# Three small products leave VectorE, items are split, and a product that waits for a bank's reading takes that bank

## The chip, the cores and the metric

One core of a Trainium2 chip runs the whole program. The metric is device time in microseconds (us), from the start of the program on the core to its end; lower is better. A profiled execution also gives a span, from the first instruction to the last.

## What is computed

Sixteen sequences x of 256 tokens with 128 features, each with a context of 64 tokens, go through two layers. Cut to what matters:

```python
# layer 0, 16 heads of 8
xn = x * rsqrt(mean(x*x) + 1e-6) * norm_w
q = xn @ Wq;  k, v = split(ctx @ Wkv)
lin = (phi(q @ Wqf) . (phi(k @ Wkf)^T v)) / (phi(q) . sum phi(k) + 1e-6)   # phi: Taylor features
kw, vw = split(xn @ Wwin)
win = softmax(mask_window(q kw^T / sqrt(8))) @ vw        # causal window of 64
x1 = x + concat(lin, win) @ Wout
# layer 1, 16 heads of 64, the keys are the 64 context tokens
q = rope(x1 @ Wq);  k = rope(ctx @ Wk);  v = ctx @ Wv
y = x1 + softmax(where(mask, q k^T / 8, -1e9)) v @ Wo
out = (y - mean(y)) * rsqrt(var(y) + 1e-3) * gamma + beta
```

All arrays are float32. The mask of the context marks which of its 64 tokens count.

## The kernel before

The unit of work is one of the 16 sequences (a batch), cut into two tiles of 128 tokens (j = 0, 1). Batches go through a pipeline of stages, one step apart: L loads x and the context and normalises (L.load, L.norm, L.xs); A makes q, k, v of layer 0 (A.xT, A.qk, A.enc, A.vw), splits q and k into bfloat16 parts (A.rest, A.mid, A.lo, A.elo), writes these stacks to scratch in HBM (A.w0 to A.w2) and reads them back in another layout (A.rd into qst, kst, qlin, klin); B is the attention of layer 0; C is layer 1. P is layer 1's keys and values, for two batches at once, so in even steps only; K holds what goes with them (K.m turns the mask bytes into mrow, K.vo copies vpair into vo); W is preparation in step 2. So 18 steps run, each with up to four batches in it. Steps 4 to 15 alternate between two lists, "even" and "odd"; steps 0 to 3, 16 and 17 have their own. The list of step 17 also holds the items of the last batch's C stage, written with a dash (C.q0').

The order within a step is written out by hand in ORDERS, as names with a tile number. Each of the five engines (PE is TensorE, DVE is VectorE, ACT is ScalarE, POOL is GpSimd, SP is SyncE, which issues every DMA) runs through the same list and issues its own part of each item, so one list sets the order of all queues, and an engine that waits holds all of its own later items.

TensorE writes its products into the 8 banks of one ring. An item named in RINGED (line 158) takes the next bank, n % 8 (method ring, line 194), and TensorE first waits until the bank's previous user, eight items back, has been read: `wait(pe, ring_drained[bank], fill - 1)`. `drained` waits for the reading of another item, for operands it left in SBUF.

The items that matter here, tile by tile:

- B.s0 to B.s3: scores of four heads each with the window, one row maximum of each by VectorE (line 990) into mx. B.m: TensorE transposes mx (line 629), ScalarE copies it (line 822), VectorE forms the rest (line 994, the tile mT, which shares its memory with feat), SyncE sends the two as rows into qst (line 478). B.t0 to B.t3: the transposed scores with the maxima taken off (lines 634, 638), exponential by ScalarE. B.lin0 to B.lin3, B.lpv: the linear attention. B.pv: probabilities times values. B.o: transposes of both (lines 662, 665). B.norm: a reciprocal (line 999), then comb (line 1003). B.cT: transpose of comb (line 670). B.op: times Wout (line 675), x1 by VectorE (line 1008). B.xT: transpose of x1 (line 679), split by VectorE into x1U and x1L (lines 870, 1015).
- C.q0 to C.q3: queries of layer 1 (lines 503 to 505), rope by ScalarE, VectorE and GpSimd; C.r0, C.r2 add on VectorE. C.s0, C.s1: scores (lines 702, 704), maximum (line 1044); C.d0, C.d1 subtract it (line 1051); C.e0, C.e1 exponential; C.n0, C.n1 sum (line 1058), reciprocal (line 1061), product on GpSimd (line 1143). C.p0, C.p1: transposes (line 711). C.y: times vo (line 719), then z, batch-norm statistics and veps on VectorE (lines 1065 to 1074), the power on GpSimd (line 1148). C.fin: zn on VectorE (line 1078), zg and yo on GpSimd, the output's DMA.
- P.k0, P.k1: keys (lines 503 to 505), rope by VectorE in three products (lines 896, 899), with tables coskm and sinkm that carry the mask and are made anew in every even step (lines 974, 975). P.t0, P.t1 transpose them; P.v0 to P.v3 are the values.
- L.norm: sums of squares by ScalarE (line 744), ms by VectorE (line 914), the power by GpSimd (line 1119).

Of the kernel before, what the change touches and what calls it, by code (L numbers as in the profile page):

```python
# [95 lines left out]
def items(text):  # L96
# [8 lines left out]
        A.vw:0 L.norm:0 L.xs:0 A.rd:0"""),
    2: items("""
        W.t0:0 A.xT:0 W.t1:0 W.k:0 W.q:0 W.m0:0 A.vw:0 A.qk:0 A.rest:0 A.mid:0 W.m1:0 W.m2:0 W.m3:0
        A.load:0 A.enc:0 A.emid:0 A.lo:0 P.v0:1 P.v1:1 P.v2:1 L.load:0 A.elo:0 B.s0:0 B.s1:0 B.s2:0 B.s3:0
        B.s0:1 B.s1:1 A.w1:0 B.m:0 B.s2:1 B.lin0:0 B.lin1:0 A.w0:0 B.s3:1 P.k0:0 A.w2:0 B.m:1 B.lin2:0
        B.lin3:0 B.t0:0 A.rd:0 B.t1:0 B.t2:0 L.norm:1 P.k1:0 B.t3:0 B.lpv:0 B.t0:1 B.t1:1 B.t2:1 B.t3:1  # L110
        B.pv:0 B.o:0 B.pv:1 B.norm:0 L.xs:1 B.cT:0 B.o:1 P.v3:1 B.norm:1 B.op:0 B.cT:1 P.t0:0 B.xT:0
        B.op:1 P.t1:0 B.xT:1 K.m:1 K.vo:1"""),
    3: items("""
        A.xT:0 C.q0:0 C.q1:0 A.load:0 C.r0:0 K.vo:1 A.enc:0 A.emid:0 B.s0:0 B.s1:0 A.qk:0 L.load:0 B.s2:0
        B.s3:0 A.rest:0 B.s0:1 C.q2:0 B.lin0:0 A.mid:0 C.s0:0 B.m:0 C.r2:0 K.m:1 B.lin1:0 C.d0:0 B.s1:1
        B.s2:1 B.lin2:0 C.q3:0 A.vw:0 A.w0:0 C.e0:0 B.s3:1 B.t0:0 B.t1:0 C.n0:0 A.w1:0 A.elo:0 B.t2:0
        B.m:1 A.lo:0 A.w2:0 B.t3:0 B.lin3:0 C.s1:0 C.d1:0 C.p0:0 C.e1:0 C.n1:0 B.pv:0 L.norm:1 B.lpv:0
        C.s0:1 B.t0:1 B.t1:1 B.t2:1 B.o:0 B.t3:1 B.norm:0 C.d0:1 C.p1:0 C.s1:1 B.cT:0 C.d1:1 C.e0:1
        C.e1:1 B.pv:1 C.n0:1 C.n1:1 L.xs:1 C.y:0 A.rd:0 B.op:0 B.o:1 C.p0:1 C.p1:1 B.norm:1 B.cT:1
        B.xT:0 C.fin:0 C.y:1 B.op:1 B.xT:1 C.fin:1"""),  # L120
# [17 lines left out]
    16: items("""  # L138
        A.xT:0 B.s0:0 B.s1:0 B.s2:0 B.s3:0 C.q0:0 A.qk:0 A.rest:0 A.load:0 C.q1:0 A.enc:0 P.v0:1 B.s0:1
        B.lin0:0 B.s1:1 C.r0:0 B.s2:1 A.mid:0 B.m:0 B.lin1:0 A.w0:0 A.emid:0 B.s3:1 C.q2:0 P.v1:1 C.s0:0  # L140
        A.elo:0 C.r2:0 B.m:1 B.lin2:0 B.lin3:0 K.m:1 P.v2:1 P.v3:1 A.lo:0 C.d0:0 C.q3:0 B.lpv:0 C.e0:0
        B.t0:0 B.t1:0 A.w2:0 C.n0:0 B.t2:0 B.t3:0 B.t0:1 B.t1:1 P.k0:0 C.s1:0 B.t2:1 K.vo:1 B.t3:1
        C.d1:0 C.e1:0 C.n1:0 B.pv:0 B.pv:1 B.o:0 B.norm:0 A.w1:0 C.p0:0 C.s0:1 B.cT:0 B.o:1 C.p1:0
        B.norm:1 C.d0:1 C.s1:1 B.op:0 C.e0:1 B.cT:1 C.d1:1 C.e1:1 C.n0:1 C.n1:1 A.rd:0 A.vw:0 P.k1:0
        B.op:1 C.y:0 B.xT:0 C.p0:1 C.p1:1 C.fin:0 B.xT:1 P.t0:0 C.y:1 C.fin:1 P.t1:0"""),
# [1089 lines left out]
```

## Time and profile before

| | before |
|---|---|
| median of 3 runs | 602.8 us |
| lowest, highest | 596.18, 603.39 us |
| the profiled execution, its time | 598.1 us |
| the profiled execution, its span | 596.3 us |
| TensorE busy | 536.6 us (90%), 6349 products |
| VectorE busy | 482.0 us (81%), 1118 instructions |
| ScalarE busy | 406.5 us (68%) |
| GpSimd busy | 275.1 us (46%) |
| mean share of DMA over the span | 58% |
| mean granted clock of TensorE | 0.989 |

Busy shares are means over the whole span, the start and the end included; "idle" in a row is the time in which an engine had nothing to run just before the instruction named, and the arrow names who ended it. The ends of TensorE's products are modelled, so gaps below about 0.2 us between them can stay unseen.

### The profile page before, as it was taken

How to read it: one execution, taken by the hardware profiler on the slowest of the kernel's cores; microseconds unless marked ns; L12 is line 12 of the kernel's file. 1: busy time of each engine (PE TensorE's matmuls, PEld its weight loads, DVE VectorE, ACT ScalarE, POOL GpSimd, SP SyncE). 2: the span in 40 equal slices, each digit the busy share in tenths (PEclk: the TensorE clock that was granted, in tenths of full speed). 3: DMA queues.
4: the chain of work that ended last, by engine and by line, in shares of the span. 5: the costliest groups of instructions: out<-in, count | busy, mean ns of one | idle time of the engine just before them, and what ended most of it. 6: DMA issues, size and time to landing. Idle time of an engine off the chain costs nothing.

```text
span 596.3 us, 17205 instructions
## 1 busy us (share of the span) xinstructions
PE 536.6 (90%) x6349; PEld 450.8 (76%) x6349; DVE 482.0 (81%) x1118; ACT 406.5 (68%) x953; POOL 275.1 (46%) x305
## 2 busy tenths in 40 slices
...
GB/s 204 148 110 141 99 105 74 84 112 141 123 51 113 115 121 78 83 111 140 121 56 112 116 119 80 83 111 135 133 48 95 133 115 94 95 114 19 27 4 15
DMA packets 151129, 59.27 MB, mean 99 GB/s; under 512 B 83334, under 2 KB 148614, under 8 KB 151046
## 3 DMA queue, kind: packets, MB, share of 16 engines
...
## 4 chain that ended last, share of the span: by engine, by line
PE 68%; DVE 16%; issue 7%; ACT 4%; DMA 2%; SPq 1%; POOL 1%; DVEq 0%; POOLq 0%; ACTq 0%
PE ring L719 9%; PE ring L704 8%; PE ring L648 5%; PE ring L503 4%; PE ring L610 4%; PE ring L613 4%; PE ring L505 4%; PE ring L634 4%; PE ring L504 3%; PE ring L638 3%; DVE mx L990 3%; PE ring L711 3%; PE ring L656 2%; PE ring L702 2%; PE ring L670 2%
## 5 line engine op out<-in xcount | busy, mean ns | idle before, releaser
L1143 POOL TENSOR_TENSOR pex<-pex,rsum 128x512 f32<-128x512 f32 x64 | 66.6, 1051 | 134.8 <-DVE rsum L1061 134.5
L1133 POOL TENSOR_TENSOR qs<-qs,sinT 128x512 f32<-128x512 f32 x60 | 76.4, 1288 | 68.8 <-ACT qs L851 68.8
L851 ACT COPY qs<-ring 64x512 f32<-64x512 f32 x128 | 74.3, 581 | 40.1 <-PE ring L505 34.2
L990 DVE TENSOR_REDUCE mx<-ring 128x4 f32<-128x512 f32 x128 | 80.7, 673 | 0.3 <-PE ring L613 0.3
L827 ACT ACTIVATE pt<-ring 128x512 f32<-128x512 f32 x128 | 69.3, 594 | 4.0 <-PE ring L638 2.4
L704 PEld LDWEIGHTS ring<-kbd,qT 128*128 128x128 f32 x512 | 68.9, 196 | 2.3
L860 ACT COPY pT<-ring 128x512 f32<-128x512 f32 x64 | 36.9, 586 | 48.3 <-PE ring L711 48.1
L704 PE MATMUL ring<-kbd,qT 128*128 128x128 f32 x512 | 69.0, 279 | 0.0
L719 PE MATMUL ring<-vo,pT 128*128 128x128 f32 x512 | 63.8, 278 | 2.6 <-ACT pT L860 2.2
L719 PEld LDWEIGHTS ring<-vo,pT 128*128 128x128 f32 x512 | 59.7, 192 | 5.2 <-issue 4.4
L856 ACT ACTIVATE pex<-pex 128x512 f32<-128x512 f32 x64 | 39.7, 631 | 24.8 <-DVE pex L1051 24.8
L1044 DVE TENSOR_REDUCE mx<-ring 128x8 f32<-128x512 f32 x64 | 43.7, 682 | 11.5 <-PE ring L704 11.5
L638 PEld LDWEIGHTS ring<-qst,kst 114*128 114x128 bf16 x512 | 39.5, 97 | 15.8
L613 PEld LDWEIGHTS ring<-kst,qst 112*128 112x128 bf16 x512 | 39.5, 97 | 15.7
L1058 DVE TENSOR_REDUCE lsum<-pex 128x8 f32<-128x512 f32 x64 | 42.8, 669 | 9.7 <-ACT pex L856 9.7
L634 PE MATMUL ring<-ident_b,window 128*128 128x512 bf16 x128 | 48.8, 381 | 1.9 <-DMA qst<-feat 1.9
L638 PE MATMUL ring<-qst,kst 114*128 114x128 bf16 x512 | 49.6, 218 | 0.0
L613 PE MATMUL ring<-kst,qst 112*128 112x128 bf16 x512 | 49.5, 218 | 0.0
L610 PE MATMUL ring<-window,ident_b 128*128 128x512 bf16 x128 | 48.9, 382 | 0.7 <-DVE pex L1051 0.7
L1023 DVE TENSOR_TENSOR qT<-ring,cosT 128x512 f32<-128x512 f32 x64 | 42.9, 677 | 5.3 <-ACT qs L851 4.2
L1137 POOL TENSOR_TENSOR qT<-qT,qs 128x512 f32<-128x512 f32 x30 | 44.0, 1467 | 4.5 <-DVE qT L1023 0.4
L1051 DVE TENSOR_TENSOR pex<-ring,mx 128x512 f32<-128x512 f32 x64 | 44.0, 687 | 1.5
...
## 6 DMA issues: line engine op xcount, KB each, us to landing
...
```

Source lines behind the costliest of these rows:

```text
L610: mm(r, ident_b[:, :], window[:, j, :, :].broadcast_to([128, 4, 128]), start=True, stop=False)
L613: last = mm(r[:, 128 * k:128 * k + 128], qst[p][0:KS, h, j, :, :].rearrange("r e t -> r (e t)"), kst[p][0:KS, h, 128 * j:128 * j + 128], s ...
L634: mm(r, window[:, j, 0, :], ident_b[:, :].rearrange("k (a t) -> k a t", a=1).broadcast_to([128, 4, 128]), start=True, stop=False)
L638: last = mm(r[:, 128 * k:128 * k + 128], kst[p][0:KT, h, 128 * j:128 * j + 128], qst[p][0:KT, h, j, :, :].rearrange("r e t -> r (e t)"), s ...
L704: last = mm(r[:, 128 * k:128 * k + 128], qT[:, 4 * i + k, 128 * j:128 * j + 128], kbd[p][:, 4 * i + k, :], start=False, stop=k == 3)
L719: last = mm(r[:, 0:128], pT[:, k // 4, k % 4, :], vo[p][:, k, :], start=k == 0, stop=k == PAIRS - 1)
L827: nc.scalar.activation(pt[:, j, 4 * g:4 * g + 4, :].rearrange("r h t -> r (h t)"), r, ACT.Exp, scale=float(HD0) ** -0.5).then_inc(ring_dra ...
L851: last = cp(qs[64 * e:64 * e + 64, n % 2, :], r[64 - 64 * e:128 - 64 * e, :])
L990: v.tensor_reduce(out=mx[:, j, 4 * g:4 * g + 4], in_=r.rearrange("t (h r) -> t h r", r=128), axis=AX.X, op=ALU.max).then_inc(ring_drained[ ...
L1051: v.tensor_tensor(out=pex[:, i, :].rearrange("t (h s) -> t h s", s=S), in0=ring[:, bank, :].rearrange("t (h s) -> t h s", s=S), in1=top, o ...
L1133: g.tensor_tensor(out=part, in0=part, in1=sin, op=ALU.mult).then_inc(c_qp, 1)
L1143: g.tensor_tensor(out=pex[:, i, :].rearrange("t (h s) -> t h s", s=S), in0=pex[:, i, :].rearrange("t (h s) -> t h s", s=S), in1=rs, op=ALU ...
```

## The change

1. VectorE is made lighter in three places. The tables coskm and sinkm go; the rope of P.k multiplies by the mask column in the same instruction (scalar_tensor_tensor in place of tensor_tensor). ms of L.norm and mrow of K.m are computed by GpSimd. SyncE's A.load now waits for the rope's result (k_kr) before it overwrites the mask column.
2. Items are split, so that other items can stand between their parts: B.norm into B.norm and B.comb, B.xT into B.xT and B.xL, C.n into C.n and C.v, C.y into C.y, C.st, C.mv and C.ve.
3. Banks are given out by a rule: an item in BEHIND takes the bank of the item it waits for, if nobody has used that bank since; any other takes the bank whose last use lies furthest back.
4. Waits that others imply are left out, on TensorE, ScalarE and VectorE.
5. All lists of ORDERS are new.

The diff's core (the lists of steps 0 to 3, 16 and 17 are left out):

```diff
     "even": items("""
-        A.xT:0 B.s0:0 B.s1:0 B.s2:0 B.s3:0 C.q0:0 C.q1:0 B.s0:1 C.r0:0 A.enc:0 B.s1:1 B.m:0 B.lin0:0
-        B.s2:1 A.qk:0 A.rest:0 C.q2:0 L.load:0 C.q3:0 P.v0:1 P.v1:1 B.lin1:0 B.lin2:0 B.s3:1 B.lin3:0 A.w0:0
-        C.r2:0 C.s0:0 B.t0:0 C.d0:0 B.m:1 A.emid:0 B.t1:0 A.load:0 B.t2:0 B.t3:0 A.elo:0 C.s1:0 C.d1:0
-        A.mid:0 B.lpv:0 A.w1:0 C.e0:0 A.lo:0 C.e1:0 C.n0:0 C.n1:0 B.pv:0 P.k0:0 B.t0:1 B.t1:1 B.t2:1
-        B.o:0 L.norm:1 A.w2:0 A.rd:0 B.t3:1 C.p0:0 C.s0:1 K.m:1 B.norm:0 C.d0:1 C.p1:0 C.s1:1 C.e0:1
-        B.pv:1 B.cT:0 P.v2:1 B.o:1 C.d1:1 C.n0:1 C.e1:1 C.n1:1 C.y:0 B.norm:1 B.op:0 C.p0:1 C.fin:0
-        L.xs:1 P.k1:0 C.p1:1 A.vw:0 B.cT:1 B.xT:0 P.t0:0 C.y:1 B.op:1 P.v3:1 C.fin:1 K.vo:1 P.t1:0
-        B.xT:1"""),
+        A.xT:0 B.s0:0 B.s1:0 B.s2:0 K.m:1 B.s3:0 C.q0:0 C.q1:0 P.v0:1 P.v1:1 B.lin0:0 B.s0:1 C.r0:0
+        A.enc:0 A.qk:0 A.rest:0 B.lin1:0 B.s1:1 B.m:0 A.load:0 B.s2:1 B.s3:1 B.lin2:0 B.lin3:0 C.q2:0 C.r2:0
+        C.q3:0 B.lpv:0 A.mid:0 B.m:1 A.emid:0 C.s0:0 A.lo:0 C.d0:0 B.t0:0 B.t1:0 A.w0:0 P.k0:0 A.elo:0
+        P.v2:1 C.e0:0 C.n0:0 C.v0:0 P.v3:1 B.t2:0 C.s1:0 B.t3:0 C.d1:0 C.e1:0 C.n1:0 B.t0:1 C.v1:0
+        B.t1:1 A.w2:0 B.t2:1 A.w1:0 B.pv:0 P.k1:0 C.p0:0 C.s0:1 C.d0:1 B.o:0 B.norm:0 C.p1:0 C.s1:1
+        C.d1:1 B.comb:0 C.e0:1 B.t3:1 C.n0:1 C.e1:1 C.v0:1 C.n1:1 C.v1:1 C.y:0 C.st:0 B.cT:0 B.pv:1
+        L.load:0 K.vo:1 B.op:0 L.norm:1 B.o:1 B.norm:1 C.p0:1 C.p1:1 A.vw:0 C.mv:0 C.ve:0 A.rd:0 B.comb:1
+        B.xT:0 C.fin:0 B.cT:1 C.y:1 C.st:1 B.op:1 L.xs:1 P.t0:0 P.t1:0 C.mv:1 B.xL:0 C.ve:1 B.xT:1
+        B.xL:1 C.fin:1"""),
     "odd": items("""
-        K.vo:1 K.m:1 B.s0:0 B.s1:0 B.s2:0 B.s3:0 A.xT:0 C.q0:0 C.q1:0 C.r0:0 B.lin0:0 B.m:0 B.s0:1
-        L.load:0 B.s1:1 B.s2:1 B.s3:1 A.enc:0 B.lin1:0 C.q2:0 A.qk:0 A.rest:0 A.w0:0 C.q3:0 B.lin2:0 B.m:1
-        B.lin3:0 A.emid:0 C.s0:0 B.t0:0 B.t1:0 A.elo:0 C.d0:0 C.r2:0 A.mid:0 C.e0:0 B.t2:0 B.t3:0 A.lo:0
-        C.n0:0 B.lpv:0 C.s1:0 C.d1:0 A.load:0 B.t0:1 C.e1:0 C.n1:0 B.t1:1 L.norm:1 B.pv:0 C.p0:0 C.s0:1
-        B.t2:1 B.t3:1 B.o:0 C.d0:1 A.w1:0 B.norm:0 C.p1:0 C.e0:1 C.s1:1 C.d1:1 C.n0:1 A.w2:0 B.cT:0
-        C.e1:1 B.pv:1 C.n1:1 C.y:0 B.o:1 B.norm:1 B.op:0 C.p0:1 C.p1:1 A.rd:0 C.fin:0 B.cT:1 L.xs:1
-        C.y:1 B.op:1 B.xT:0 A.vw:0 B.xT:1 C.fin:1"""),
+        A.xT:0 B.s0:0 B.s1:0 B.s2:0 C.q0:0 B.s3:0 C.q1:0 C.r0:0 B.s0:1 A.enc:0 A.qk:0 B.m:0 K.vo:1
+        A.rest:0 B.lin0:0 L.load:0 C.q2:0 B.s1:1 B.s2:1 A.w0:0 B.lin1:0 C.q3:0 A.emid:0 B.lin2:0 B.s3:1 B.lin3:0
+        A.mid:0 C.s0:0 K.m:1 B.t0:0 A.w1:0 C.r2:0 B.t1:0 C.d0:0 B.m:1 B.t2:0 B.t3:0 A.vw:0 C.e0:0
+        A.elo:0 A.lo:0 A.w2:0 C.s1:0 C.d1:0 C.n0:0 C.e1:0 A.load:0 B.lpv:0 B.pv:0 B.t0:1 B.t1:1 C.v0:0
+        C.n1:0 B.t2:1 B.t3:1 C.v1:0 L.norm:1 B.o:0 B.norm:0 B.comb:0 C.p0:0 C.s0:1 C.d0:1 C.p1:0 A.rd:0
+        C.s1:1 C.d1:1 C.e0:1 B.cT:0 B.pv:1 C.n0:1 C.v0:1 C.e1:1 B.op:0 C.n1:1 C.v1:1 B.o:1 B.norm:1
+        B.comb:1 C.y:0 C.st:0 C.p0:1 C.mv:0 B.cT:1 C.p1:1 B.xT:0 C.ve:0 B.xL:0 C.fin:0 L.xs:1 B.op:1
+        C.y:1 C.st:1 C.mv:1 C.ve:1 B.xT:1 B.xL:1 C.fin:1"""),
...
+BEHIND = {"B.m": "B.s3", "B.lpv": "B.lin3", "B.pv": "B.t3", "B.cT": "B.o", "B.op": "B.cT", "B.xT": "B.op", "C.y": "C.p1"}
...
+    def bank_for(self, name, j):
+
+        ahead = (BEHIND.get(name.rstrip("'"), "") + name[len(name.rstrip("'")):], j)
+        if ahead in self.place and self.user[self.place[ahead][0]] == (self.number, ahead):
+            bank = self.place[ahead][0]
+        else:
+            bank = min(range(NRING), key=lambda n: self.used[n])
+        self.turn += 1
+        self.used[bank] = self.turn
+        self.fills[bank] += 1
+        self.user[bank] = (self.number, (name, j))
+        return bank, self.fills[bank]
...
                     if name == "B.m":
-                        for g in range(4):
-                            drained(pe, ring_drained, st, f"B.s{g}", j, own=bank)
+                        drained(pe, ring_drained, st, "B.s3", j, own=bank)
...
-                v.tensor_tensor(out=pairs(dst_a), in0=pairs(src), in1=cos.broadcast_to([128, 4, 2 * HD1]), op=ALU.mult)
+                v.scalar_tensor_tensor(out=pairs(dst_a), in0=pairs(src), scalar=mcol[:, :], in1=cos.broadcast_to([128, 4, 2 * HD1]),
+                                       op0=ALU.mult, op1=ALU.mult)
...
-                    if name == "L.norm":
-                        dve.wait_ge(a_ssq, b.at(2, 2))
-                        v.tensor_scalar(ms[:, :], ssq[:, :], 1.0 / D, 1e-6, ALU.mult, ALU.add).then_inc(a_ms, 1)
...
-                            v.tensor_scalar(coskm[:, :], cosk[:, :], mcol[:, :], None, ALU.mult).then_inc(k_cos, 1)
-                            v.tensor_scalar(sinkm[:, :], sink[:, :], mcol[:, :], None, ALU.mult).then_inc(k_cos, 1)
-                            dve.wait_ge(k_cos, b.same(2, 2))
...
-                    if name == "K.m":
-                        dve.wait_ge(in_m[p], b.same(32, 32))
-                        v.tensor_scalar(mrow[p][0:3, :], mrow_u[p][:, :], -1.0, big3[:, :], ALU.add, ALU.mult).then_inc(k_mrow, 1)
...
                     if name == "L.norm":
+                        pool.wait_ge(a_ssq, b.at(2, 2))
+                        g.tensor_scalar(ms[:, :], ssq[:, :], 1.0 / D, 1e-6, ALU.mult, ALU.add).then_inc(a_ms, 1)
...
+                    if name == "K.m":
+                        pool.wait_ge(in_m[p], b.same(32, 32))
+                        g.tensor_scalar(mrow[p][0:3, :], mrow_u[p][:, :], -1.0, big3[:, :], ALU.add, ALU.mult).then_inc(k_mrow, 1)
```

In step 2 the list now begins with W.t0, W.t1, A.xT, W.m0, W.m1 (before: W.t0, A.xT, W.t1); in step 17 C.q0', C.r0' and C.q1' now stand ahead of C.y:0.

## Rows read from the trace of the kernel before

**Rows 1.** The head of the page.
```profile
span 596.3 us, 17205 instructions
```

**Rows 2.** Busy time by stretch: start, even part, end; columns name the engines.
```profile
0.00:72.00 72.00, 47.47 (x429) 36.62 (x429) 40.05 (x91) 35.83 (x93) 19.23 (x32) 0.98 0.77 145
72.00:541.00 469.00, 450.00 (x5503) 380.42 (x5503) 402.49 (x943) 344.77 (x812) 233.61 (x249) 1.00 0.62 102
541.00:596.30 55.30, 39.10 (x422) 33.73 (x419) 39.44 (x86) 25.94 (x49) 22.23 (x26) 0.91 0.07 16
```

**Rows 3.** Waits of the whole span: us in total, times, longest us.
```profile
PE ring L526 <- ACT xs L750: 16.9, 2, 8.6
```

**Rows 4.** Waits of TensorE from 100 to 540 us.
```profile
PE ring L629 <- DVE mx L990: 3.4, 6, 0.6
PE ring L679 <- DVE x L1008: 3.1, 6, 0.7
PE ring L711 <- DVE kb L899: 3.0, 6, 0.7
PE ring L503 <- DVE feat L994: 2.4, 6, 0.4
PE ring L670 <- DVE comb L1003: 1.9, 6, 0.4
```

**Rows 5.** Timeline of TensorE: start, length, line, tiles [idle before <- releaser].
```profile
209.53 0.27 PE L629 MATMUL ring<-ident,mx 128*16 128x128 f32 x1 [0.56 <-DVE mx L990]
...
215.25 0.38 PE L634 MATMUL ring<-ident_b,window 128*128 128x512 bf16 x1
...
236.71 0.27 PE L629 MATMUL ring<-ident,mx 128*16 128x128 f32 x1
...
243.29 0.38 PE L634 MATMUL ring<-ident_b,window 128*128 128x512 bf16 x1
...
266.21 0.38 PE L610 MATMUL ring<-window,ident_b 128*128 128x512 bf16 x1
```

**Rows 6.** Timeline of VectorE, even step.
```profile
239.80 0.27 DVE L994 TENSOR_TENSOR feat<-ring,feat 16x128 bf16<-16x128 f32 x1
...
250.96 1.08 DVE L975 TENSOR_SCALAR sinkm<-sink,mcol 128x128 f32<-128x128 f32 x1
```

**Rows 7.** Timeline of SyncE, and landings of line 478 (209 to 216) and 468.
```profile
240.09 1.89 SPq L478 DMA_DIRECT2D qst<-feat  x2
...
DMA to landing us min/median/max: 2.2/2.4/2.5
...
255.54 2.95 SPq L468 DMA_DIRECT2D kst<-stack  x1
...
DMA to landing us min/median/max: 8.7/8.7/8.7
```

**Rows 8.** Groups of VectorE by line: busy us, mean ns | idle before, releaser.
```profile
L896 DVE TENSOR_TENSOR ka<-ring,coskm 128x512 f32<-128x512 f32 x16 | 11.0, 685 | 0.3
...
L1078 DVE TENSOR_SCALAR zn<-z,mv,rstd 128x128 f32<-128x128 f32 x32 | 10.9, 341 | 4.8 <-POOL rstd L1148 4.8
...
L1065 DVE TENSOR_TENSOR z<-ring,x 128x128 f32<-128x128 f32 x32 | 9.3, 290 | 26.9 <-PE ring L719 26.8
...
L984 DVE TENSOR_SCALAR mrow<-mrow_u,big 3x64 bf16<-3x64 uint8 x16 | 7.2, 448 | 0.0
L975 DVE TENSOR_SCALAR sinkm<-sink,mcol 128x128 f32<-128x128 f32 x8 | 7.0, 876 | 0.0
...
L914 DVE TENSOR_SCALAR ms<-ssq 128x2 f32<-128x2 f32 x16 | 6.7, 422 | 9.8 <-ACT junk L744 9.8
...
L974 DVE TENSOR_SCALAR coskm<-cosk,mcol 128x128 f32<-128x128 f32 x8 | 3.8, 476 | 1.0 <-DMA mrow_u<-in_mask_BxS_bf 1.0
```

**Rows 9.** GpSimd: its group of line 1148, and its timeline from 231 us.
```profile
L1148 POOL TENSOR_TENSOR rstd<-veps,minus_half 128x1 f32<-128x1 f32 x32 | 17.8, 556 | 31.4 <-DVE veps L1074 31.3
...
249.91 2.05 POOL L1143 TENSOR_TENSOR pex<-pex,rsum 128x512 f32<-128x512 f32 x2 [5.12 <-DVE rsum L1061]
```

More of the change, by code:

```diff
@@ L109 @@
[L109 to L112, printed above, removed]
-    3: items("""
[L114 to L120, printed above, removed]
@@ L138 @@
-    16: items("""
[L139 to L145, printed above, removed]
@@ new lines @@
+    16: items("""
+        A.xT:0 B.s0:0 B.s1:0 C.q0:0 A.load:0 C.q1:0 B.s2:0 B.s3:0 C.r0:0 A.enc:0 B.lin0:0 P.v0:1 A.qk:0
+        A.rest:0 B.lin1:0 A.emid:0 B.s0:1 B.s1:1 P.v1:1 B.s2:1 A.w0:0 B.s3:1 B.lin2:0 A.mid:0 A.vw:0 C.s0:0
+        B.m:0 A.elo:0 C.d0:0 B.m:1 A.lo:0 A.w2:0 C.q2:0 C.q3:0 A.w1:0 P.k0:0 C.r2:0 P.v2:1 P.k1:0
+        A.rd:0 B.lin3:0 B.t0:0 B.t1:0 B.t2:0 C.e0:0 C.n0:0 C.v0:0 B.t3:0 B.lpv:0 C.s1:0 C.d1:0 B.pv:0
+        C.e1:0 C.n1:0 C.v1:0 B.t0:1 B.t1:1 B.o:0 B.t2:1 C.p0:0 C.s0:1 B.norm:0 B.t3:1 C.d0:1 C.e0:1
+        C.p1:0 B.comb:0 C.s1:1 B.pv:1 C.d1:1 C.n0:1 C.v0:1 C.e1:1 C.n1:1 C.v1:1 P.t0:0 B.cT:0 C.y:0
+        C.st:0 B.o:1 B.norm:1 B.op:0 C.p0:1 B.comb:1 C.p1:1 K.m:1 B.xT:0 B.cT:1 P.v3:1 K.vo:1 B.xL:0
+        C.mv:0 B.op:1 C.ve:0 C.fin:0 C.y:1 B.xT:1 C.st:1 B.xL:1 C.mv:1 P.t1:0 C.ve:1 C.fin:1"""),
@@ L184, in __init__ @@
         self.items = [x for x in self.items if stage_of(*self.own(x[0])) is not None]
-        ringed = [x for x in self.items if x[0].rstrip("'") in RINGED]
-        self.start = last.end if last is not None else 0
-        self.end = self.start + len(ringed)
-        self.place = {x: self.start + n for n, x in enumerate(ringed)}
+        self.turn = last.turn if last is not None else 0
+        self.used = list(last.used) if last is not None else [0] * NRING
+        self.fills = list(last.fills) if last is not None else [0] * NRING
+        self.user = list(last.user) if last is not None else [None] * NRING
+        self.place = {}
+        for x in self.items:
+            if x[0].rstrip("'") in RINGED:
+                self.place[x] = self.bank_for(*x)
+    def bank_for(self, name, j):
[9 more added lines that the diff above has]
+        return bank, self.fills[bank]
     def own(self, name):
@@ L194, in ring @@
     def ring(self, name, j):
-        n = self.host.place[name + self.mark, j]
-        return n % NRING, n // NRING + 1
+        return self.host.place[name + self.mark, j]
 STAGES = 4
@@ L641, in emit @@
                     if name == "B.pv":
-                        for n in range(4):
-                            drained(pe, ring_drained, st, f"B.t{n}", j, own=bank)
+                        drained(pe, ring_drained, st, "B.t3", j, own=bank)
                         for n, e, o in itertools.product(range(2), range(2), range(2)):
@@ L651, in emit @@
                     if name == "B.lpv":
-                        for i in range(4):
-                            drained(pe, ring_drained, st, f"B.lin{i}", j, own=bank)
+                        drained(pe, ring_drained, st, "B.lin3", j, own=bank)
                         for k in range(PAIRS):
```

101 lines of the change are left out of this document (59 added, 42 removed).

## The prediction, made before the changed kernel was seen

> **What bounds the kernel now.** I read the page's head first, then the busy time by stretch, the waits of TensorE, the timelines of TensorE, VectorE and SyncE over one pair of steps, and the groups by line. The profiled execution spans 596.3 us and took 598.1 us, so 1.8 us lie around the span [rows 1]. The work is a chain of 18 steps; from 72 to 541 us fourteen of them run evenly, 469/14 = 33.5 us each. There TensorE is busy 450.0 of 469.0 us, VectorE 402.5, ScalarE 344.8, GpSimd 233.6 [rows 2]. TensorE is the bound, and 19.0 us of idle time is all that a better order can take out of the even part. The start (0 to 72) holds 24.5 us of TensorE idle time, the end (541 to 596.3) 16.2 us [rows 2]: there latencies rule, two waits, 16.9 us together, for the first two batches' xs alone [rows 3].
>
> Who ends TensorE's idle time in the even part? From 100 to 540 us five waits recur once in each pair of steps, six times each, and all end with VectorE: 3.4 us for the row maxima (B.m after B.s3), 3.1 us for x1 (B.xT after B.op), 3.0 us for a bank that the rope of P.k still reads, 2.4 us for a bank that B.m's subtraction (feat) still holds, 1.9 us for comb (B.cT) [rows 4]. Sum 13.8 us. Two of the five, 5.4 us, are pure waits for a bank; the other three, 8.4 us, are a product placed too soon behind VectorE's long queue. So a lighter VectorE counts here although it isn't the busiest: it is late where its load peaks. For example, TensorE transposes the maxima at 236.71 but VectorE gets to the subtraction only at 239.80 [rows 5, 6].
>
> **The change, part by part.** (1) coskm and sinkm go: 8 each of 476 and 876 ns, together 10.8 us [rows 8]. Their real worth is less even: sinkm took 1.08 us from 250.96 while GpSimd's product ran from 249.91 [rows 6, 9]; it stood on the chain before the rope whose bank TensorE then waited for. In their place the rope's three products become scalar_tensor_tensor, 48 instructions. The trace has none. Lower bound: no dearer (the tensor_tensor of 128x512 takes 685 ns). Upper bound: a pointer scalar costs what it seems to in zn beside z, 341 against 290 ns, 51 ns each, 48 x 0.05 = 2.4 us [rows 8]. A gain is excluded by the same number of elements. I take 1 us; net 9.8 us less on VectorE. (2) ms (16 of 422 ns) and mrow (16 of 448 ns) move to GpSimd: 13.9 us off VectorE [rows 8]. On GpSimd no such operation stands; nearest are its 128x1 power with 556 ns (upper) and nothing below zero cost (lower); 32 x 0.556 = 17.8 us at most on an engine with half its time free [rows 2, 9]. Behind ms in GpSimd's queue stand rstd, rstd1 and the normalising product of pex; ms waits for ScalarE's sums, but rstd behind it waited for the same sums before, so nothing new is blocked. mrow waits for mask bytes loaded a step before: covered; without that cover a step would lose the load's flight of some 2.4 us [rows 7]. Together VectorE loses 23.7 of 482 us, a load of 82% instead of 86% in the even part.
>
> A sentence beside this: the Trainium skill (GPSIMD Engine Reference, the table of specifications) says the SBUF interfaces are shared with VectorE, with contention for VectorE instructions in a two-port mode or with two SBUF inputs. The sinkm row agrees: 1.08 us for 128x128 beside a GpSimd product. By that rule 17.8 us more of GpSimd work would slow other VectorE products on SBUF, and the sum would be up to a few us poorer.
>
> (3) Splitting: reciprocal, batch-norm and x1L pieces become items of their own (B.comb, B.xL, C.v, C.st, C.mv, C.ve). No instruction is added; other work fills the time in which VectorE waited for its own result. It is hidden under TensorE's work in the even part and helps only at the end. (4) Waits go from the queues of TensorE, VectorE and ScalarE: no row prices them; lower bound 0, upper bound the time that TensorE lost with no releaser. I take 0.
>
> (5) Banks. Before, an item waits for the user eight items back. Now B.m, B.lpv, B.pv, B.cT, B.op, B.xT and C.y take the bank of the item whose reading they wait for anyway, and the rest take the one left longest. Replayed over one pair of steps: of 110 items 24 keep a bank, and the TensorE work between two users of a bank grows only from 4.0 to 4.25 us in the median, so the rule by itself is worth little. For the two waits: P.k0's bank is used again after 4.4 us of TensorE work instead of 3.8, and its rope has 1.35 us less ahead of it (coskm, sinkm); the bank of B.m:0 in odd steps after 3.0 instead of 3.2, but B.m:0 stands 1.6 us of TensorE work later in the step, with only 0.4 us more of VectorE's work ahead. Both should go: 5.4 us.
>
> (6) The order of every step is new. What it does for the three queue waits, counted in TensorE work (items at their spacing in the timeline: B.s and B.t 0.45, C.s 1.11, C.q 0.70, B.pv 1.03, B.lpv 0.98, C.y 1.9 us), in odd steps, where they stand: B.xT:1 came 0.6 us behind B.op:1 and now has C.y:1 between, 1.9 us; B.cT:1 came 1.4 us behind B.o:1, now 2.4; but B.m:1 came 3.2 us behind B.s3:1 and now comes 2.3 us behind it, less cover against a lighter queue. I expect the first two to go (5.0 us) and the third to halve (1.7 of 3.4): 6.7 us.
>
> (7) What is late next. The maxima return by DMA: B.m, ScalarE's copy, VectorE's subtraction, two DMAs into qst, then B.t0. At present the subtraction starts at 239.80, the two DMA instructions at 240.09 last 1.89 us, each lands 2.2 to 2.5 us after issue, and B.t0 starts at 243.29: just in time, 6.6 us after B.m [rows 5 to 7]. In the new order the TensorE work between B.m:0 and B.t0:0 is 5.0 us in even steps (6.6 before) and 4.8 in odd (6.5); for tile 1 in odd steps 4.5 against 5.2 before (209.53 to 215.25 with the idle time). Part of the shorter distance is harmless, since B.m now stands later (8.0 instead of 5.2 us of work into the even step) and VectorE is less behind there. I charge 0.1 to 0.2 us for each of the 28 returns in the even part, 4 us. Second, SyncE's queue: in even steps K.vo (two copies of vo) now stands ahead of A.rd. The last part of kst was issued at 255.54 and landed 8.7 us later, at 264.2; B.s0 of the next step started at 266.21, 2.0 us of margin [rows 5, 7]. The copies go partly into the gap in which A.rd waits for the stacks to land. I charge 0.
>
> **The sum.** Even part: 5.4 + 6.7 gained, 4 given back: 8 us. Start: ms no longer stands behind VectorE's clearing of the stacks, and W.t1 goes ahead of A.xT into an 8.5 us hole [rows 3]: 1.5 us. End: 16.2 us idle, in which the splits and an earlier C.q0' help: 1.5 us. Together 11 us: 598.1 - 11 = 587 us by the profiled execution. The shown runs have a median of 602.8, 4.7 us above it, range 596.2 to 603.4. I set the forecast midway between 587 and 602.8 - 11 = 592: 590 us.
>
> **Rivals.** A. As summed, 583 to 596 us; chance 0.50. B. The idle time only moves: TensorE's waits are replaced by others of the same kind, because a queue of 86% load becomes one of 82% and the items' latencies stay; 596 to 603 us; chance 0.24. For it: the five waits are but 0.4 to 0.8 us each, smaller than what one misplaced item costs. C. More is gained: gaps under 0.17 us are hidden in modelled ends, the start and end shrink by 5 us; 19 x 0.7 + 5 = 18 us, 575 to 583 us; chance 0.12. D. The other side: the maxima return too late. B.t0 then waits in every step for both tiles; the distance shrank by up to 1.7 us. Without the 4 us charged for it above, 15 us are gained; so it takes (12 + 15)/28 = 1.0 us at each of 28 returns to be 2% slower than 602.8, and 1.2 us would give 602.8 - 15 + 34 = 622 us. Against it: VectorE is less behind at B.m. Chance 0.14, 604 to 624 us, with its middle at 616. That A.rd's data are late is part of B: two copies of 256 KB ahead can cost at most some 3 us, less the 2.0 of margin, 7 times.
>
> **How the numbers follow.** A measurement of this kernel can tell about 2% (12 us, 590.7) from no change. Faster by over 2%: C and six tenths of A, 0.42. Slower by over 2% (above 614.9): D's greater part, 0.10. Within: 0.48. The range 577 to 605 leaves out the far end of C and most of D, 2 in 10; A's own range is 583 to 596.
>
> **What would show it.** Right: VectorE's busy time near 460 us; no rows for a wait of TensorE on kb or feat; TensorE idle between 72 and 541 us about 11 instead of 19 us. Wrong: a new wait of B.t0's product (the line with ident_b, window) for the DMA qst<-feat, or of B.s0's (window, ident_b) for kst; GpSimd's ms or mrow over 0.6 us; the rope's products over 0.75 us for 128x512.

## The result, and the profile after

The changed kernel takes 605.61 us, median of 20 runs (600.76 to 613.34), the one before 601.02 us in as many runs beside it (596.18 to 604.07). The ratio is 1.0072, 95% interval 1.0044 to 1.01: slower by 0.7%, with faster by 2% forecast. Three of the 20 runs of the changed kernel, 611.3 to 613.3 us, fell in a slower state; they are in the median and the range, but not in the ratio. The profiled execution took 605.3 us and spans 603.5 us, 7.2 more than before [rows 1].

The head of the page after, and its part 4, the chain that ended last, by engine:
```profile
span 603.5 us, 16263 instructions
...
PE 542.5 (90%) x6349; PEld 453.1 (75%) x6349; DVE 473.2 (78%) x1070; ACT 405.5 (67%) x953; POOL 282.5 (47%) x337
...
PE 32%; DVE 28%; SPq 11%; issue 10%; DMA 10%; ACT 5%; POOL 3%; DVEq 0%; POOLq 0%; ACTq 0%
```
A fifth of the chain is now SyncE's issuing and the DMA transfers. Before it was 3%.

The even part can be compared best between two points of the same work: from the A.xT of step 4 to that of step 16, with 4730 products in it (one record more or less). Busy time there (columns as in [rows 2]), before:
```profile
97.23:500.54 403.31, 387.60 (x4730) 328.38 (x4729) 348.32 (x816) 298.00 (x706) 205.35 (x217) 1.00 0.62 104
```
and after:
```profile
94.65:505.68 411.03, 391.79 (x4731) 328.59 (x4729) 342.02 (x781) 298.22 (x708) 210.26 (x242) 1.00 0.63 103
```
The stretch became 7.7 us longer. TensorE's idle time grew from 15.7 to 19.2 us, though VectorE's load fell by 6.3 us. There is a second loss that no wait shows: the same products count as busy for 391.8 us instead of 387.6, 4.2 us more, at the same granted clock of 1.00. The ends of matmuls are modelled, and a start that is late by 0.1 or 0.2 us still falls inside the modelled length of the product before it. Such a gap is counted as busy.

The waits of TensorE from 100 to 540 us, beside [rows 4]:
```profile
PE ring L657 <- DMA qst<-feat: 7.9, 6, 1.9
PE ring L634 <- DMA kst<-stack: 3.6, 4, 1.4
PE ring L723 <- DVE qT L1050: 2.7, 7, 0.6
PE ring L527 <- DVE rest L946: 1.2, 6, 0.2
PE ring L686 <- ACT oT L849: 1.2, 6, 0.2
PE ring L696 <- ACT combT L859: 1.1, 6, 0.2
PE ring L647 <- DVE mx L997: 0.8, 4, 0.2
```
Of the five waits of [rows 4], 13.8 us, only 0.8 us for the maxima are left. In their place B.t0 (L657) waits for the maxima's return by DMA and B.s0 (L634) for the stacked keys, 11.5 us together, and then come small ones (0.8 us more, in four single waits, stand below these rows). This is one of the late returns, in an odd step, for tile 1; first the timeline of TensorE:
```profile
210.56 0.28 PE L652 MATMUL ring<-ident,mx 128*16 128x128 f32 x1
...
214.67 1.08 PE L670 MATMUL ring<-pt,vw 128*32 128x64 f32 x64
217.63 0.38 PE L657 MATMUL ring<-ident_b,window 128*128 128x512 bf16 x1 [1.88 <-DMA qst<-feat]
```
then that of VectorE:
```profile
211.03 1.45 DVE L1050 TENSOR_TENSOR qT<-qT,qs 128x512 f32<-128x512 f32 x1
212.40 0.68 DVE L1061 TENSOR_TENSOR pex<-ring,mx 128x512 f32<-128x512 f32 x1
213.00 0.27 DVE L1001 TENSOR_TENSOR feat<-ring,feat 16x128 bf16<-16x128 f32 x1
```
that of GpSimd:
```profile
210.66 1.27 POOL L1157 TENSOR_TENSOR qT<-qT,qs 128x512 f32<-128x512 f32 x1
211.92 0.74 POOL L1139 TENSOR_SCALAR mrow<-mrow_u,big 3x64 bf16<-3x64 uint8 x1
```
and that of SyncE, with the landings of line 502 between 205 and 219 us:
```profile
212.65 1.08 SPq L419 DMA_DIRECT2D stack<-mid  x2
214.09 2.11 SPq L502 DMA_DIRECT2D qst<-feat  x2
```
```profile
DMA to landing us min/median/max: 1.7/2.2/3.1
```
The same return before: B.m at 209.53, B.t0 at 215.25 [rows 5], 5.7 us. Now it takes 7.1 us, from 210.56 to 217.63. The subtraction stands behind C.r's combination (1.45 us) and a softmax subtraction, the transfer starts 3.5 us after B.m, and it lands up to 3.1 us after its issue, where 2.5 was the most before [rows 7]. TensorE's work between the two ends at 215.75. So it is both: the new list puts B.t0 closer, and the way back became longer.

Why C.r's combination takes 1.45 us can be read in the groups of VectorE by line:
```profile
L1061 DVE TENSOR_TENSOR pex<-ring,mx 128x512 f32<-128x512 f32 x64 | 43.9, 687 | 1.5
L1050 DVE TENSOR_TENSOR qT<-qT,qs 128x512 f32<-128x512 f32 x32 | 43.4, 1358 | 4.5 <-POOL qs L1153 4.4
...
L950 DVE TENSOR_TENSOR lo<-rest,mid 128x512 bf16<-128x512 f32 x16 | 13.9, 869 | 0.7 <-ACT mid L778 0.7
L917 DVE SCALAR_TENSOR_TENSOR kb<-ring,mcol,sink 128x256 f32<-128x256 f32 x32 | 13.8, 474 | 0.0
...
L913 DVE SCALAR_TENSOR_TENSOR ka<-ring,mcol,cosk 128x512 f32<-128x512 f32 x16 | 11.6, 724 | 0.5 <-PE ring L529 0.5
```
It needs 1358 ns in the mean, twice the 687 ns of a subtraction of the same shape that reads PSUM; with the old lists (below) it needs 865 ns. The timelines show where the time goes. GpSimd's product of the other half of qT had begun first, at 210.66, and ended at 211.93; VectorE's sum ended 0.55 us after that, at 212.48. In the whole trace 34 such sums stand: each of the 29 that began at least 0.09 us behind a GpSimd product of 128x512 ended 0.55 us after that product, and the five others took 682 to 694 ns. So VectorE stood for the rest of GpSimd's product and then did its own work. In the groups of GpSimd, these are the two instructions that moved there:
```profile
L1139 POOL TENSOR_SCALAR mrow<-mrow_u,big 3x64 bf16<-3x64 uint8 x16 | 9.3, 582 | 0.8 <-DMA mrow_u<-in_mask_BxS_bf 0.8
L1133 POOL TENSOR_SCALAR ms<-ssq 128x2 f32<-128x2 f32 x16 | 3.2, 201 | 46.7 <-ACT junk L765 46.1
```

### The profile page after: what moved, and what is told of

The parts are those of the page before. It is cut to its first block, busy times and chain, and to the rows that moved or that the text cites. A ratio compares the mean times of both kernels' runs of the same rounds, so it can differ in the third digit from the quotient of the medians.

```text
span 603.5 us, 16263 instructions
## 1 busy us (share of the span) xinstructions
PE 542.5 (90%) x6349; PEld 453.1 (75%) x6349; DVE 473.2 (78%) x1070; ACT 405.5 (67%) x953; POOL 282.5 (47%) x337
## 4 chain that ended last, share of the span: by engine, by line
PE 32%; DVE 28%; SPq 11%; issue 10%; DMA 10%; ACT 5%; POOL 3%; DVEq 0%; POOLq 0%; ACTq 0%
DVE mx L997 8%; PE ring L740 7%; DMA kst<-stack 6%; SPq L419 4%; DVE qT L1034 3%; DVE qT L1050 3%; DMA qst<-feat 3%; PE ring L725 3%; PE ring L732 3%; PE ring L670 3%; PE ring L696 3%; SPq L458 2%; ACT qs L868 2%; PE ring L657 2%; PE ring L661 2%
## 5 line engine op out<-in xcount | busy, mean ns | idle before, releaser
L1163 POOL TENSOR_TENSOR pex<-pex,rsum 128x512 f32<-128x512 f32 x64 | 66.2, 1048 | 100.4 <-DVE rsum L1074 100.4
L1153 POOL TENSOR_TENSOR qs<-qs,sinT 128x512 f32<-128x512 f32 x60 | 76.6, 1292 | 66.6 <-ACT qs L868 66.6
L740 PE MATMUL ring<-vo,pT 128*128 128x128 f32 x512 | 66.2, 284 | 0.7 <-ACT pT L877 0.7
L740 PEld LDWEIGHTS ring<-vo,pT 128*128 128x128 f32 x512 | 62.0, 198 | 2.1 <-ACT pT L877 2.0
L657 PE MATMUL ring<-ident_b,window 128*128 128x512 bf16 x128 | 48.8, 381 | 9.3 <-DMA qst<-feat 9.2
L634 PE MATMUL ring<-window,ident_b 128*128 128x512 bf16 x128 | 49.0, 383 | 3.9 <-DMA kst<-stack 3.6
L1050 DVE TENSOR_TENSOR qT<-qT,qs 128x512 f32<-128x512 f32 x32 | 43.4, 1358 | 4.5 <-POOL qs L1153 4.4
L1157 POOL TENSOR_TENSOR qT<-qT,qs 128x512 f32<-128x512 f32 x30 | 39.8, 1327 | 11.8 <-DVE qT L1034 9.2
```

The source lines that it names most:

```text
L657: mm(r, window[:, j, 0, :], ident_b[:, :].rearrange("k (a t) -> k a t", a=1).broadcast_to([128, 4, 128]), start=True, stop=False)
L740: last = mm(r[:, 0:128], pT[:, k // 4, k % 4, :], vo[p][:, k, :], start=k == 0, stop=k == PAIRS - 1)
L1050: v.tensor_tensor(out=qT[:, 2 * n:2 * n + 2, :], in0=qT[:, 2 * n:2 * n + 2, :], in1=part, op=ALU.add).then_inc(c_qr[0], 1)
L1153: g.tensor_tensor(out=part, in0=part, in1=sin, op=ALU.mult).then_inc(c_qp, 1)
L1163: g.tensor_tensor(out=pex[:, i, :].rearrange("t (h s) -> t h s", s=S), in0=pex[:, i, :].rearrange("t (h s) -> t h s", s=S), in1=rs, op=ALU ...
```

## The experiments

Fourteen kernels were run. "After" is the changed kernel; a pair is the time from one A.xT of an even step to the next, as the timeline of TensorE shows it, from step 4 on.

| kernel | ratio to before | 95% interval | median us | span us | pairs us |
|---|---|---|---|---|---|
| before | 1 | | 601.0 | 596.3 | 67.1 to 67.4 |
| after | 1.0072 | 1.0044 to 1.01 | 605.6 | 603.5 | 67.6 to 69.9 |
| e1_w1_behind_bm | 1.0066 | 1.0041 to 1.009 | 605.2 | 605.9 | 67.0 to 75.0 |
| e2_vo_behind_read | 1.0022 | 0.9998 to 1.0047 | 602.7 | 599.9 | 67.0 to 70.5 |
| e3_both | 0.9987 | 0.9959 to 1.0014 | 599.8 | 598.6 | 66.2 to 70.7 |
| e4_light_only | 0.9873 | 0.9846 to 0.99 | 593.9 | 590.9 | 66.4 to 66.6 |
| e5_banks_only | 0.9963 | 0.9933 to 0.9993 | 599.3 | 594.5 | 66.8 to 67.1 |
| e6_new_order_old_banks | 1.0119 | 1.0067 to 1.017 | 608.1 | 605.5 | 67.1 to 70.9 |
| e7_old_lists | 0.9821 | 0.9779 to 0.9862 | 591.5 | 589.6 | 66.0 |
| e8_old_lists_old_banks | 0.9882 | 0.984 to 0.9923 | 593.9 | 592.6 | 66.2 |
| e10_new_start | 0.9804 | 0.9775 to 0.9834 | 589.1 | 586.7 | 66.0 to 67.5 |
| e11_new_end | 0.9859 | 0.9823 to 0.9895 | 593.1 | 589.6 | 66.0 |
| e12_new_odd | 0.9919 | 0.9889 to 0.9948 | 597.1 | 595.2 | 64.7 to 68.0 |
| e13_new_even | 1.0087 | 1.006 to 1.0114 | 606.2 | 604.1 | 67.8 to 69.7 |
| e14_new_even_vo | 1.0046 | 1.0014 to 1.0079 | 603.7 | 603.5 | 67.8 to 68.6 |
| e15_new_odd_w1 | 0.988 | 0.9831 to 0.9928 | 592.7 | 590.5 | 64.2 to 67.6 |

**The two late copies: e1, e2, e3.** The kernel after, with one item or both moved down in a list. Both items make SyncE issue copies ahead of the late ones.
```diff
 odd list (e1, e3)
-... B.t0:0 A.w1:0 C.r2:0 B.t1:0 C.d0:0 B.m:1 B.t2:0 ...
+... B.t0:0 C.r2:0 B.t1:0 C.d0:0 B.m:1 A.w1:0 B.t2:0 ...
 even list (e2, e3)
-... L.load:0 K.vo:1 B.op:0 ... C.ve:0 A.rd:0 B.comb:1 ...
+... L.load:0 B.op:0 ... C.ve:0 A.rd:0 K.vo:1 B.comb:1 ...
```


> The changed kernel with A.w1:0 of odd steps behind B.m:1 instead of ahead of it; only SyncE issues anything for A.w1, so no compute engine's order changes. Theory 1 (SyncE's queue): the shifted maxima of tile 1 leave late and land late because two stack copies are issued ahead of them; then the six waits of B.t0 for qst<-feat, 7.9 us between 100 and 540 us, fall to under 3 us, and the span falls by about 5 us, to ratio 0.999 of the kernel before. Theory 2 (the compute order): ScalarE's copy and VectorE's subtraction come late whatever SyncE does; then the waits stay above 6 us and the time stays at ratio 1.007.

> The changed kernel with K.vo:1 of even steps behind A.rd:0 instead of ahead of it; only SyncE is touched. Theory 1: kst lands about 1.2 us earlier (SyncE's two instructions for vo), and the waits of B.s0 for kst<-stack in odd steps, 3.6 us in four places, go; span about 3 us shorter, ratio 1.002. Theory 2 (SyncE's place does not matter, since the copies are bounded by the landing of the stacks): no change, ratio 1.007.

> Both moves of the two runs before together. Theory 1: the two gains add, 8 to 10 us off the changed kernel, ratio 0.991 to 0.994 of the kernel before. Theory 2: no change, 1.007. If one late transfer hid the other, the sum is larger than the two alone.

The waits of TensorE from 100 to 540 us in e1:
```profile
PE ring L634 <- DMA kst<-stack: 8.8, 5, 2.6
PE ring L657 <- DMA qst<-feat: 3.5, 4, 1.2
```
in e2:
```profile
PE ring L657 <- DMA qst<-feat: 8.1, 6, 2.0
...
PE ring L634 <- DMA kst<-stack: 1.6, 3, 1.1
```
and in e3:
```profile
PE ring L657 <- DMA qst<-feat: 3.8, 5, 1.3
PE ring L634 <- DMA kst<-stack: 3.4, 2, 1.8
```
In e1 4.4 of the 7.9 us for qst<-feat go, and 5.2 us for kst<-stack come. SyncE has one queue, and the copies that A.w1 issues into the stack are what the next kst is read from: sent later, they let kst come later. That is read from the order of the items; e15 below, with the same move, shows the same exchange. The expected 0.999 did not come. e1's profiled execution also lost some 3 us in which TensorE ran at the lower clock (last section). In e2 2.0 us of the wait for kst go; the intervals of its ratio and of after's just touch. Both moves take 11.5 us of late copies down to 7.2 and the time down by 0.85%, to that of before and no further; 0.991 to 0.994 had been expected. In e3 the stretch of 4730 products takes 406.7 us, with 393.5 busy and 13.2 idle: the idle time is below that of before, and the time called busy 5.9 us above it. The queue's order was a cause, then, but not the one that eats what a lighter VectorE brings.

**One part alone: e4, e5.** e4 is the kernel before with what the prediction numbers (1) and (2) only: the rope by scalar_tensor_tensor with mcol, no coskm and sinkm, ms and mrow on GpSimd. e5 is the kernel before with the rule for banks only (`Step.__init__` and `bank_for` of after, the waits and lists as they were).
```diff
 e4, in before.py
-                            v.tensor_scalar(coskm[:, :], cosk[:, :], mcol[:, :], None, ALU.mult).then_inc(k_cos, 1)
-                            v.tensor_scalar(sinkm[:, :], sink[:, :], mcol[:, :], None, ALU.mult).then_inc(k_cos, 1)
 e5, in before.py
-        n = self.host.place[name + self.mark, j]
-        return n % NRING, n // NRING + 1
+        return self.host.place[name + self.mark, j]
```


> The kernel before with part 1 of the change alone: the rope multiplies by the mask column, ms and mrow on GpSimd; old lists, old banks, old items. If VectorE's load is what ends TensorE's waits, VectorE's busy time falls by about 20 us, the five waits of 13.8 us between 100 and 540 us fall to about 9, ratio 0.992. If the waits come from latency and place alone, they stay within 2 us and the ratio is 0.998 to 1.0. If the moved work slows GpSimd's and VectorE's products on SBUF, the ratio is above 1.

> The kernel before with the new bank rule alone: old lists, old items, VectorE as before. If the rule is worth little (the median work between two users of a bank grows by 6%), only the two waits for a bank, on kb and on feat, 5.4 us between 100 and 540 us, go: ratio 0.991 to 1.0. If giving up the strict rotation takes room from the other items, new waits for a reading appear on TensorE and the ratio is above 1.002.

The lighter VectorE alone is worth 1.3%, more than anything else in the change. VectorE's busy time fell from 482.0 to 463.9 us, 18.1 less (some 20 expected), though the new instructions on GpSimd are there, and C.r's combination stayed at 885 ns (905 before): moving work to GpSimd did not slow it. The waits of TensorE from 100 to 540 us in e4:
```profile
PE ring L628 <- DVE mx L980: 4.3, 7, 0.9
PE ring L678 <- DVE x L998: 3.0, 6, 0.5
PE ring L502 <- DVE feat L984: 1.9, 6, 0.3
```
The waits for kb and comb of [rows 4] (3.0 and 1.9 us) are gone without a new list and without the rule for banks; those for mx and x (3.0 us) and the bank wait for feat (1.9 us) stay, 9.2 us together, and 1.6 us for pT came. The banks alone give 0.4%, and in e5 the bank waits for kb and feat stay at 2.7 us each. What ended the wait for kb is the rope's lighter queue, not the choice of bank.

**The order against the rest: e6, e7, e8.** e6 is after with banks in strict rotation. e7 is after with the lists of before, each new item right behind the one that it was split from. e8 is e7 with the rotation.
```diff
 e6 and e8, in bank_for
-        if ahead in self.place and self.user[self.place[ahead][0]] == (self.number, ahead):
-            bank = self.place[ahead][0]
-        else:
-            bank = min(range(NRING), key=lambda n: self.used[n])
+        bank = self.turn % NRING
 e7 and e8, the lists of before with the new items put in, for example
-        B.xT:1"""),
+        B.xT:1 B.xL:1"""),
```


> The changed kernel with the banks in strict rotation, all else as changed. Theory that the new lists lean on the rule: new waits for a reading, ratio 1.012 or more against the kernel before. Rival, the rule is nearly free of effect here too: 1.005 to 1.009, as the changed kernel's 1.007.

> The changed kernel with the lists of the kernel before; each new item stands right behind the one it was split from, so that every engine's order is that of before; light VectorE, the bank rule and the waits left out stay. Theory 1, the lists are all that costs: it is at least as fast as the light kernel alone (0.987), 0.980 to 0.988, and has no waits of TensorE for kst or qst<-feat. Rival, the bank rule or the waits left out share in the loss: 0.992 or more.

> As the run before, with the banks in strict rotation. Against the light kernel alone it adds only that waits are left out: if these are free, 0.985 to 0.989, the same as that kernel within its interval; if each costs its engine some time, below 0.984. Against the run before it prices the bank rule: 0.002 to 0.008 higher if the rule takes the waits on kb and feat away, level if the lighter VectorE has taken them already.

e7 is the run that decides. All of the change but its new lists gives 0.9821; with them it is 1.0072. The new order costs some 2.5%; every other part that was measured is a gain or nothing. The waits of TensorE from 100 to 540 us in e7, and the stretch from step 4's A.xT to step 16's:
```profile
PE ring L646 <- DVE mx L991: 3.6, 7, 0.8
PE ring L717 <- issue: 2.3, 6, 0.4
PE ring L734 <- ACT pT L871: 2.1, 6, 0.3
PE ring L521 <- DVE feat L995: 1.9, 6, 0.3
PE ring L694 <- DVE x L1012: 1.9, 6, 0.3
```
```profile
98.97:495.16 396.19, 385.18 (x4730) 327.81 (x4730) 332.36 (x779) 297.57 (x705) 210.28 (x241) 1.00 0.63 106
```
No wait for a DMA is among them, and the six pairs take 66.0 us each. Against this stretch after needs 14.8 us more: 8.2 of it is idle time of TensorE (11.0 here), and 6.6 is time called busy for the same products. In the groups of VectorE of e7, the two groups that had grown in after are back at 865 and 686 ns (lo<-rest,mid), the scalar_tensor_tensor is not cheaper:
```profile
L1044 DVE TENSOR_TENSOR qT<-qT,qs 128x512 f32<-128x512 f32 x32 | 27.7, 865 | 0.0
L907 DVE SCALAR_TENSOR_TENSOR ka<-ring,mcol,cosk 128x512 f32<-128x512 f32 x16 | 11.9, 746 | 3.4 <-PE ring L523 3.1 <-DMA mrow_u<-in_mask_BxS_bf 0.2
```
With banks in rotation e8 is at 0.9882 and e6 at 1.0119. In both pairs the rule for banks comes out some 0.5% ahead, as in e5 by itself, though the intervals of each pair overlap. Splits and waits left out are worth nothing that shows: e8 (0.9882) against e4 (0.9873).

**Which list: e10 to e13.** e7 with one set of the new lists at a time: those of steps 1 to 3, those of 16 and 17, the odd one, the even one.
```diff
 e13 (in e12 the same for "odd", in e10 for 1, 2 and 3, in e11 for 16 and 17)
     "even": items("""
-        A.xT:0 B.s0:0 B.s1:0 B.s2:0 B.s3:0 C.q0:0 C.q1:0 B.s0:1 C.r0:0 ...
+        A.xT:0 B.s0:0 B.s1:0 B.s2:0 K.m:1 B.s3:0 C.q0:0 C.q1:0 P.v0:1 ...
```


> The kernel with the old lists (ratio 0.982) and the new lists of steps 1, 2 and 3 alone. The changed kernel stood at the A.xT of step 4 at 94.7 us, the kernel before at 97.2, the kernel with old lists at 99.0. If the start's gain is real and lasts, the A.xT of step 4 comes at 95 us and the ratio is 0.974 to 0.978. If it is paid back in the first even steps (they enter with other distances), the ratio stays at 0.982.

> The kernel with the old lists and the new lists of steps 16 and 17 alone. From the A.xT of step 16 to the end the changed kernel took 97.8 us, that of old lists 94.4 us. If the lists cost this, the ratio is 0.986 to 0.989; if it was the half clock under the last C.y alone, it stays at 0.980 to 0.984.

> The kernel with the old lists and the new odd list alone. Theory 1, the loss in the even part is late transfers: the waits of B.t0 for qst<-feat return, some 1.3 us in each of six odd steps, no wait for kst (the even list issues the reads that odd steps wait for): ratio 0.993 to 1.0. Theory 2, it is spread over many short gaps on TensorE in both lists: ratio 0.988 to 0.992 with no single wait above 0.5 us.

> The kernel with the old lists and the new even list alone. Theory 1: the waits of B.s0 in odd steps for kst return, some 0.6 us in each, but shorter, since the old odd list starts with C items behind B.s; no waits for qst<-feat: ratio 0.986 to 0.992. Theory 2: spread short gaps, C.r waits beside GpSimd's product (its mean goes from 0.87 to above 1.1 us): 0.988 to 0.994 without any kst wait.

Against e7's 0.9821, the new start can't be told from nothing (0.9804, where 0.974 to 0.978 had been expected if its gain lasts), nor by its ratio the new end (0.9859). The traces say more: e10's step 4 begins 4.2 us earlier than e7's, and its first pair gives 1.5 us of it back; from step 16's A.xT to the end e11 takes 97.9 us and e7 94.4, and of the 3.5 us some 1.7 are the last C.y at half pace (3.79 against 2.05 us). The odd list costs 1.0%, the size that the short gaps were to have, but with the late copy of the other theory; the even one costs 2.7%, more than either theory gave. These don't add up: 3.7% for the two alone, 2.5% for all four lists together. Items of one batch cross from an even step into the next odd one, so a new list beside an old one is a third order. The waits in e12 and e13:
```profile
PE ring L652 <- DMA qst<-feat: 9.2, 6, 2.2
```
```profile
PE ring L629 <- DMA kst<-stack: 4.6, 4, 1.7
```
Each list has its own late copy. e10 has the lowest median of the study, 589.1 us; its interval overlaps that of e7.

**Late copies or short gaps: e14, e15.** e13 with K.vo:1 behind A.rd:0 (the move of e2), and e12 with A.w1:0 behind B.m:1 (that of e1). No product moves.

> The kernel after with the old lists and the new list of even steps (1.0087 of before, 606.2 us), and in that list K.vo:1 moved behind A.rd:0. Theory S (late copies): the 4.6 us that TensorE waited there for kst<-stack in 100 to 540 go, and with them what followed on the other engines; the time falls by 7 us or more, to 599 us or less, ratio 0.997 or below. Theory G (the order itself, by many short gaps between products and copies): the best pair of steps of that kernel had no such wait and still took 67.8 us for 66.0 of the old lists, so some 1.8 us in each of 7 pairs stay, 12.6 us over the 589.6 of the old lists; the time falls by 4.6 us at most, to about 602 us, ratio 1.001 to 1.004, and the pairs come out at 67.5 to 68.2 us.

> The kernel after with the old lists and the new list of odd steps (0.9919 of before, 597.1 us), and in that list A.w1:0 moved behind B.m:1, so that SyncE issues qst<-feat before the copies of A.w1. Theory S (late copies): of the 9.2 us that TensorE waited for qst<-feat in 100 to 540 five or more go, and the time with them: 592 us or less, ratio 0.985 or below, near the old lists' 0.9821. Theory G (the order itself): the waits shrink but the pairs stay at 66.7 to 68 us, and the time at 595 to 598 us, ratio 0.989 to 0.993.

The wait for kst in e14, and its stretch from step 4's A.xT to step 16's:
```profile
PE ring L629 <- DMA kst<-stack: 1.0, 2, 0.6
```
```profile
99.21:507.64 408.43, 394.60 (x4729) 327.10 (x4729) 338.69 (x779) 300.16 (x705) 208.58 (x241) 1.00 0.63 103
```
The late copy is nearly gone, yet the pairs stay at 67.8 to 68.6 us against 66.0, and the ratio is 1.0046. The stretch is 12.2 us longer than e7's. Only 2.8 us of that is idle time of TensorE (13.8 against 11.0); 9.4 us is time called busy for the same products (394.6 against 385.2). For the even list the theory of the order itself holds, with a little more time than the 1.001 to 1.004 that it gave. One place shows how such time arises. In e7 ScalarE's copy of oT had been made in time:
```profile
189.96 0.38 PE L677 MATMUL ring<-ident,lT 128*128 128x128 f32 x2
190.17 0.38 PE L680 MATMUL ring<-ident,oT 128*128 128x128 f32 x2
```
and in e14 it had not:
```profile
258.86 0.38 PE L678 MATMUL ring<-ident,lT 128*128 128x128 f32 x2
259.42 0.44 PE L681 MATMUL ring<-ident,oT 128*128 128x128 f32 x2 [0.18 <-ACT oT L844]
```
From one start to the next it is 0.21 us there and 0.56 here, of which the profile calls 0.18 a wait. This place comes once in a pair of steps, so it makes 0.35 us of the 2.0 that a pair lost; the rest lies in other places, and which they are was not followed up.

In e15 the ratio comes down to 0.988, between what the two theories gave (0.985 or below, 0.989 to 0.993), and its interval holds both; its 592.7 us stand beside a lower median of before (599.3) than e12's 597.1 us (601.8). Its trace tells more:
```profile
97.79:495.74 397.95, 382.35 (x4729) 328.89 (x4729) 332.95 (x776) 296.09 (x708) 211.70 (x240) 1.00 0.64 105
```
The stretch takes 4.2 us less than e12's 402.1 and 1.8 more than e7's. The wait for qst<-feat fell from 9.2 to 4.8 us, and one of 3.7 us for kst<-stack, in two places, has come. These 8.5 us are more than all that the odd list still costs, and its time called busy is 2.8 us below e7's. So for the odd list it is the copies: where a pair has none that is late, it takes 64.2 us, less than the 66.0 of the old lists.

## Why the prediction was wrong

**What held.** Part (1) and (2): a lighter VectorE ends waits of TensorE, for a bank (kb) and for comb, and is worth 1.3% (e4). ms takes 201 ns on GpSimd, inside its bounds; mrow takes 582 after, a little over the 556 set as the upper one, and 308 with the old lists (e4, e7). At 211.92 above it takes 0.74 us and ends 0.18 us after VectorE's sum, so there it stood behind that sum. Nothing behind the two was held up: e4 shows no new wait for GpSimd. Part (4) at zero and part (5) "worth little" held, 0.4% for the rule alone (e5).

**Part (1), a size.** The rope's products take 724 to 746 ns for 128x512 where 685 was the tensor_tensor; for kb's 128x256 it is 474 against 415 ns. Together 16 x 39 + 32 x 59 ns = 2.5 us: that is at the upper bound of 2.4 us, and 1 us was the wrong choice. Nor did VectorE come near the 460 us busy that was named as the sign of being right: it has 473.2. In e4 and e7, with 463.9 and 463.2, most of the 23.7 us does go; in after 9.3 us of it came back, above all through C.r's combination (43.4 us in sum against 28.3 in e4). The sentence on contention with GpSimd had expected this from 17.8 us more of GpSimd work; the 8.5 us of e4 did not do it, the order did, by putting the sums behind GpSimd's products.

**Part (6), the step that failed.** It asked of the new lists only what they do to the waits that were there. On that it was right: 13.0 of the 13.8 us went, with 12.1 forecast. But 6.4 us of it go in e7 too, without any new list, and 4.6 in e4 by the load alone. What a new list does to all other distances was put at zero, but for the two transfers of part (7). The runs price it at 2.5%, some 14 us: new listed waits of 0.2 us (rest, oT, combT) and of up to 0.6 us (qT), gaps hidden in busy time (6.6 us against e7), late copies, and C.r's combination moved behind GpSimd's products, 1358 against 865 ns. The sign that the prediction had named, 11 us of TensorE idle time from 72 to 541 us, came out as 22.1 (469 - 446.9).

**Part (7), right in kind and wrong in size.** It named both late transfers. It charged 4 us for the maxima over 28 returns; in 100 to 540 us they cost 7.9 us, all at tile 1 of odd steps, none in the even steps, where the distance in the list had shrunk as much. The distance was counted, but the way back was taken as it had been, and grew from 5.7 to 7.1 us. For kst it charged 0, by a margin of 2.0 us against "some 3 us" of copies; that cost 3.6 us at four places. The copies of vo are part of it, since e2 takes 2.0 us of this away.

**Part (3) and the ends of the sum.** The start did gain: step 4's A.xT comes at 94.65 us, 97.2 before (and 99.0 in e7). From step 16's A.xT on the end lost 2 us where 1.5 were to be gained; its last C.y took 3.78 us after and 2.02 before; the granted clock from 590 us to the end was 0.60 in the mean, so most of it ran at the lower of the two levels.

**The account.** Waits of TensorE in the even part: 13.0 us gained, against 11.5 for late copies and 7.0 for small listed waits less 1.9 of such before, so 3.6 us lost; with the 4.2 hidden it makes 7.8. That agrees with the 7.7 us from step 4's A.xT to step 16's, 411.0 us against 403.3, where 8 were to be gained. Rival B (the idle time only moves) came nearest in kind, for part of the loss was no idle time at all, and its range 596 to 603 stopped short of the result; rival D's mechanism was there, but at six returns and 1.3 us each, not at 28.

**Not settled.** No run splits the even list further, so which change of place makes the short gaps is open. That C.r's slower combination costs time beyond the 2.7 us that TensorE waits for it is argued from the chain of one return, and no kernel tried it alone. No kernel joined the new start with the new odd list and late copies cured in it, either.
